# Cross-attention on eight cores: Wk laid out by quads of heads, Q's first block ahead of the keys' transposes, a third quad scaled on GpSimd

## Chip, cores and metric

The kernel runs on the 8 cores of one Trainium2 chip, each core with one element of the batch. The metric is the device time in microseconds of the slowest core. Before the change the median of three runs is 50.33 us.

## What is computed

Each core has x (112 x 512) and a context (375 x 512). The mask is all ones here, but it is applied. All data is float32.

```python
a = layer_norm(ctx, gamma, beta)
Q = heads(x @ Wq.T); K = heads(a @ Wk.T); V = heads(a @ Wv.T)      # 16 heads of 32
attn = softmax(where(mask, Q @ K.T * 32 ** -0.5, -inf))
out = x + tanh(gate) * (concat(attn @ V) @ Wo.T)
```

## The kernel before

Each engine has its own queue, and the order in each is written out by hand; they meet by semaphores only.

**Tiling.** The 375 keys are three chunks (128, 128, 119), held as z with keys on the partitions. The model's 512 columns are four blocks k of 128 (KB). The 16 heads are four quads q of four (Q): the 128 rows of one quad's K or Q fill the partitions. The last key column of zt (column S) holds beta, so that its projection comes out of the same products.

**Exact products.** Weights and normalised keys are split into a high part rounded to float32r and a low part, and `part3` multiplies high by high, high by low and low by high. For Wv the high part is made by ScalarE (`high_wv`) and the low part by VectorE (`low_wv`). For Wk and Wo the high part is made by GpSimd (`high_wk`, `high_wo`) and the low part by VectorE (`low_wk`, `low_wo`). The keys' high part is a scaled evacuation by ScalarE (`high_z`), the low part VectorE's (`low_z`). Q is projected in plain float32.

**Loads.** SP's queue (lines 173 to 187) has the two first chunks of keys, Wv's blocks 0 and 1, the last keys, Wv's blocks 2 and 3, xT, four blocks of Wq, four of Wk, Wo in two halves, and x. A block of Wk holds rows 128k to 128k + 127 of Wk.T with all 512 columns, that is, all four quads.

**TensorE.** Its order (lines 361 to 396): 58 warm-up products on zeros; the eight transposes of the first two chunks; the mask spread over the partitions; V of these two chunks for each k (`project_early_v`, 24 products); block 0 of Q; the four transposes of the last keys; blocks 1 to 3 of Q; keys of quads 0 and 1; scores of quad 0; keys of quad 2; scores of quad 1; and so on. Then come 48 transposes of the probabilities (`transpose_p`, 12 for each quad), two transposes of inverses, the products with V and the output projection.

The order of the waits in the keys' projection matters here. For each quad q the inner loop runs over k, and at quad 0 each k waits for its block of Wk (lines 258 to 277):

```python
def project_k(q, k):
    if q == 0:
        ...
        pe.wait_ge(zl_ready[k], 2)
        pe.wait_ge(wkl_dve, k + 1)
    ...
    cols = slice(128 * q, 128 * (q + 1))
    mm = part3(banks[:, K_BANKS[q], 0:SE], (wk_hi[:, k, cols], wk_lo[:, k, cols]), ...)
```

**Softmax.** VectorE takes the scores of a head out of their bank with the mask added and keeps the maximum (`maxima`, line 558); ScalarE takes the exponential with its sum (`exp`, line 445); VectorE inverts four sums (`inverses`, line 564). For the first `FIRST` quads GpSimd multiplies the probabilities with these inverses (`normalise_p`, line 674), which the quad's transposes wait for. For the other quads GpSimd spreads the inverses (`spread_inverses`), TensorE transposes them, and VectorE multiplies the attention's output (`scale_o`).

Of the kernel before, what the change touches and what calls it, by code (L numbers as in the profile page):

```python
# [5 lines left out]
F32 = mybir.dt.float32  # L6
# [15 lines left out]
DMA = 16  # L22


def build(nc, x, xT, ctx_in, mask, wqT, wkT, wvT, woT, small, out):
    T, D = x.shape
# [10 lines left out]

    FIRST = 2

# [6 lines left out]
    with ExitStack() as stack:  # L46
# [6 lines left out]
        xt, wq = sb("xt", [128, KB, T]), sb("wq", [128, KB, D])  # L53
        wk, wk_hi, wk_lo = sb("wk", [128, KB, D]), sb("wk_hi", [128, KB, D], F32R), sb("wk_lo", [128, KB, D], F32R)
        wv, wv_hi, wv_lo = sb("wv", [128, KB, D]), sb("wv_hi", [128, KB, D], F32R), sb("wv_lo", [128, KB, D], F32R)
# [42 lines left out]
        WARM_BANK = 2  # L98
        MASK_BANK = 3
        Q_BANK = 3  # L100
# [51 lines left out]
        @block.sync  # L152
        def _(sp):
            def load_block(dst, src, k, loaded):
                sp.dma_start(dst[:, k, :], src[128 * k:128 * (k + 1), :]).then_inc(loaded[k], DMA)  # L155

            def load_half_wo(half):
                blocks = slice(KB // 2 * half, KB // 2 * (half + 1))
                sp.dma_start(wo[:, blocks, :], woT.rearrange("(k p) n -> p k n", p=128)[:, blocks, :]).then_inc(wo_loaded[half], DMA)

            def load_keys(c):
                sp.dma_start(z[:, c, :], ctx_in[128 * c:128 * (c + 1), :]).then_inc(ctx_loaded[c], DMA)  # L162

            def load_last_keys():
                sp.dma_start(z[0:EVEN, C - 1, :], ctx_in[EARLY:EARLY + EVEN, :]).then_inc(ctx_loaded[C - 1], DMA)
                sp.dma_start(z[EVEN:KEYS[C - 1], C - 1, :], ctx_in[EARLY + EVEN:S, :]).then_inc(ctx_loaded[C - 1], DMA)  # L166

            def store(half):
                cols = slice(HALF * half, HALF * (half + 1))
                sp.wait_ge(y_ready, half + 1)  # L170
                sp.dma_start(out[:, cols], rows[:, half, :]).then_inc(out_stored, DMA)

            load_keys(0)
            load_keys(1)
            load_block(wv, wvT, 0, wv_loaded)
            load_block(wv, wvT, 1, wv_loaded)
            load_last_keys()
            load_block(wv, wvT, 2, wv_loaded)
            load_block(wv, wvT, 3, wv_loaded)
            sp.dma_start(xt[:, :, :], xT).then_inc(xt_loaded, DMA)  # L180
            for k in range(KB):
                load_block(wq, wqT, k, wq_loaded)
            for k in range(KB):
                load_block(wk, wkT, k, wk_loaded)
            load_half_wo(0)
            load_half_wo(1)
            sp.dma_start(rows[:, :, :], x.rearrange("t (h n) -> t h n", h=2)).then_inc(x_loaded, DMA)
            store(0)
            sp.wait_ge(out_stored, 2 * DMA)

        @block.tensor
        def _(pe):
# [53 lines left out]
            def project_q(k):  # L246

                if k == 0:

                    pe.wait_ge(mask_ready, 1)  # L250
                    pe.wait_ge(xt_loaded, DMA)
                pe.wait_ge(wq_loaded[k], DMA)
                for q in range(Q):
                    mm = nc.tensor.matmul(banks[:, Q_BANK, T * q:T * (q + 1)], wq[:, k, 128 * q:128 * (q + 1)], xt[:, k, :],  # L254
                                          start=(k == 0 and q == 0), stop=(k == KB - 1), skip_group_check=True)
                if k == KB - 1:
                    mm.then_inc(q_done, 1)

            def project_k(q, k):
                if q == 0:  # L260
                    if k == 0:
                        pe.wait_ge(bh_ready, 1)
                        pe.wait_ge(bl_ready, 1)
                    pe.wait_ge(zl_ready[k], 2)
                    pe.wait_ge(wkl_dve, k + 1)
                if k == 0:
                    if q < KB - 1:

                        pe.wait_ge(zl_ready[q], 2)
                    else:  # L270

                        pe.wait_ge(k_ready, 1)
                cols = slice(128 * q, 128 * (q + 1))
                mm = part3(banks[:, K_BANKS[q], 0:SE], (wk_hi[:, k, cols], wk_lo[:, k, cols]),
                           (zt_hi[:, k, :], zt_lo[:, k, :]), k == 0, k == KB - 1)
# [3 lines left out]
            def scores(q):  # L279

                pe.wait_ge(k_ready, q + 1)
                for g in range(PER_QUAD):
                    h = PER_QUAD * q + g
                    earlier = [m for m in range(h) if S_BANKS[m] == S_BANKS[h]]
                    if h == 0:
                        pe.wait_ge(q_ready, 1)

                        pe.wait_ge(v_ready, C - 1)
                        pe.wait_ge(zl_ready[KB - 1], 2)
                    if earlier:  # L290
# [70 lines left out]
            keep_busy(WARM_UP)  # L361
            pe.wait_ge(ident_ready, 1)
            transpose_z(0)
            transpose_z(1)
            spread_mask()
            for k in range(KB):
                project_early_v(k)
            project_q(0)
            transpose_z(2)
            for k in range(1, KB):  # L370
                project_q(k)
# [132 lines left out]
        def _(dve):  # L504
# [28 lines left out]

            def low_wk(k):
                dve.wait_ge(wkh_pool, k + 1)
                nc.vector.tensor_tensor(wk_lo[:, k, :], wk[:, k, :], wk_hi[:, k, :].bitcast(F32), ALU.subtract).then_inc(wkl_dve, 1)  # L536

# [8 lines left out]
            def add_beta_k(q):  # L546
# [3 lines left out]
                                        ALU.add).then_inc(k_ready, 1)  # L550

            def maxima(q):

                if q == 0:
                    dve.wait_ge(mask_ready, 1)
                dve.wait_ge(s_done, q + 1)
                for h in range(PER_QUAD * q, PER_QUAD * (q + 1)):
                    nc.vector.tensor_tensor_reduce(probs[:, h, 0:S], banks[0:T, S_BANKS[h], 0:S], mask_bias[:, :], -SCALE,  # L558
                                                   -SCALE * LEAST_MAX, ALU.add, ALU.min, nbias[:, h:h + 1]).then_inc(max_ready, 1)

            def inverses(q):
                heads = slice(PER_QUAD * q, PER_QUAD * (q + 1))
                dve.wait_ge(exp_ready, PER_QUAD * (q + 1))
                nc.vector.reciprocal(inverse[:, heads].unsqueeze(2), probs[:, heads, S:SE]).then_inc(inv_ready, 1)  # L564

# [47 lines left out]
            low_wk(1)  # L613
            low_wk(2)
            low_wk(3)
            add_beta_k(0)
            low_wo(0)
# [4 lines left out]
            maxima(1)  # L622
            inverses(0)
            low_wo(2)
            add_beta_k(3)
            maxima(2)
            inverses(1)
            low_wo(3)
            maxima(3)
            inverses(2)  # L630
            copy_pt(0, 1)
# [18 lines left out]
        def _(pool):  # L650
# [11 lines left out]

            def high_wk(k):
                pool.wait_ge(wk_loaded[k], DMA)
                nc.gpsimd.tensor_scalar(wk_hi[:, k, :], wk[:, k, :], 1.0, 1.0, ALU.mult, ALU.mult).then_inc(wkh_pool, 1)  # L665

# [29 lines left out]
            shift_keys(2)  # L696
            for k in range(KB):
                high_wk(k)
            for k in range(KB):
# [51 lines left out]
```

## Time and profile before

| | us |
|---|---|
| median of three runs | 50.33 (49.97 to 53.54) |
| the profiled execution | 49.81 |
| its span, first to last instruction, slowest core (core 3) | 47.9 |
| spans of the eight cores | 47.3 to 47.9 |
| TensorE busy | 42.9 (89% of the span) |
| VectorE busy | 31.3 (65%) |
| ScalarE busy | 24.4 (51%) |
| GpSimd busy | 15.6 (33%) |

Times inside the profile are microseconds from the start of the span, and of core 3 where no core is named. The profiled execution's time is 1.9 us more than its span, which is launch and finish around the instructions. In the rows, PE is TensorE's products and PEld its weight loads, DVE is VectorE, ACT ScalarE, POOL GpSimd, and SPq the queue of SyncE that issues the loads. Products overlap in their pipeline, so that a row's duration for several of them is less than the sum of their lengths. An `x32` in a float32 product counts two instructions for each of the 16 in the code. What an engine waited for before an instruction stands in brackets.

### The profile page before, as it was taken

What the parts mean: (1) busy time and instruction counts of PE and PEld (TensorE: products, weight loads), DVE (VectorE), ACT (ScalarE), POOL (GpSimd) and SP (SyncE); (2) the same over time, 40 slices, a digit from 0 to 9 for tenths busy, and PEclk for the clock granted to TensorE, in tenths of its full rate; (3) what the DMA queues carried; (4) which work ended last, traced back from release to release, by engine and by line L of the source; (5) the groups of instructions that cost most, each with busy time, mean ns of one, the idle gap of its engine ahead of it and who ended that gap; (6) DMA issues with size and microseconds to landing.
All of it is one profiled execution on the core that took longest, in us unless ns stands there. A gap on an engine that the chain in (4) does not pass through costs nothing.

```text
span 47.9 us, 1063 instructions; the slowest of 8 cores (47.3 to 47.9 us)
## 1 busy us (share of the span) xinstructions
PE 42.9 (89%) x389; PEld 35.5 (74%) x389; DVE 31.3 (65%) x89; ACT 24.4 (51%) x65; POOL 15.6 (33%) x31
## 2 busy tenths in 40 slices
PE   2999959999999995799999999999999999999600
PEld 2999736878889993589669397464788999989500
DVE  0009968799700099929369999999988784670510
ACT  0555029984064934000009959599999966440000
POOL 3300650000810589499400001996970200000000
PEclk9999999999999999999999999999999999999999
DMA  0499597999999999830000000000000000000042
GB/s 0 57 373 179 116 274 262 350 270 297 366 303 313 366 301 291 308 118 2 0 0 0 7 0 7 14 0 0 0 0 0 0 0 0 14 0 0 0 126 66
DMA packets 3381, 5.72 MB, mean 119 GB/s; under 512 B 489, under 2 KB 841, under 8 KB 3376
## 3 DMA queue, kind: packets, MB, share of 16 engines
q1 hardware_dynamic: 3102, 5.54, 39.3%
q10 hardware_dynamic: 274, 0.12, 1.0%
q8 instruction: 3, 0.05, 0.4%
q14 instruction: 2, 0.02, 0.1%
HBM read 5.43 MB, written 0.23 MB: 118 GB/s over the span
## 4 chain that ended last, share of the span: by engine, by line
PE 52%; DMA 17%; SPq 13%; DVE 8%; issue 2%; POOL 1%
DMA wk<-wkT 17%; PE banks L194 12%; PE banks L316 10%; PE banks L196 9%; PE banks L195 9%; SPq L155 9%; PE banks L295 7%; PE banks L340 5%; DVE wk_lo L536 5%; DVE zt_lo L531 2%; SPq L162 2%; POOL wk_hi L665 1%; DVE rows L588 1%; SPq L166 1%; SPq L180 1%
## 5 line engine op out<-in xcount | busy, mean ns | idle before, releaser
L445 ACT ACTIVATE probs<-probs,nbias 112x375 f32<-112x375 f32 x16 | 9.5, 598 | 7.8 <-DVE nbias L558 7.8
L558 DVE CUSTOM_DVE_ANT_0 probs<-banks,mask_bias 112x375 f32<-112x375 f32 x16 | 7.8, 539 | 0.4 <-PE banks L295 0.4
L674 POOL TENSOR_SCALAR probs<-probs,inverse 112x376 f32<-112x376 f32 x8 | 5.2, 663 | 6.8 <-DVE inverse L564 6.8
L194 PE MATMUL banks<-zt_hi,wk_hi 128*128 128x376 f32 x16 | 5.8, 366 | 0.8 <-DVE wk_lo L536 0.8
L358 PE MATMUL banks<-zeros 128*128 128x128 bf16 x58 | 5.0, 270 | 0.9 <-POOL zeros L684 0.9
L358 PEld LDWEIGHTS banks<-zeros 128*128 128x128 bf16 x58 | 4.8, 127 | 0.9 <-POOL zeros L684 0.9
L536 DVE TENSOR_TENSOR wk_lo<-wk,wk_hi 128x512 fp32r<-128x512 f32 x4 | 3.0, 788 | 3.8 <-POOL wk_hi L665 3.8
L195 PE MATMUL banks<-zt_lo,wk_hi 128*128 128x376 f32 x16 | 5.3, 334 | 0.0
L196 PE MATMUL banks<-zt_hi,wk_lo 128*128 128x376 f32 x16 | 5.3, 333 | 0.0
L653 POOL TENSOR_TENSOR rstd<-var_eps,minus_half 128x1 f32<-128x1 f32 (+1 forms) x3 | 2.3, 782 | 8.9 <-DVE var_eps L515 8.9
L316 PE MATMUL banks<-ident,probs 112*128 112x112 f32 (+1 forms) x48 | 5.1, 261 | 0.0
L316 PEld LDWEIGHTS banks<-ident,probs 112*128 112x128 f32 (+1 forms) x48 | 4.7, 140 | 0.4
L194 PEld LDWEIGHTS banks<-zt_hi,wk_hi 128*128 128x128 f32 x16 | 3.0, 187 | 2.7 <-issue 2.4
L507 DVE BATCH_NORM_STATS2 stats<-z 128x6 f32<-128x512 f32 (+1 forms) x3 | 2.1, 687 | 3.6 <-DMA z<-ctx_in 3.6
L569 DVE COPY probs_t<-banks 128x448 f32<-128x448 f32 (+1 forms) x6 | 3.7, 622 | 0.8 <-PE banks L316 0.4
L665 POOL TENSOR_SCALAR wk_hi<-wk 128x512 fp32r<-128x512 f32 x4 | 3.1, 799 | 3.0 <-DMA wk<-wkT 3.0
L254 PE MATMUL banks<-xt,wq 128*128 128x112 f32 x32 | 3.9, 274 | 0.0
L254 PEld LDWEIGHTS banks<-xt,wq 128*128 128x128 f32 x32 | 3.8, 192 | 0.1
L437 ACT ACTIVATE wv_hi<-wv 128x512 fp32r<-128x512 f32 x4 | 2.5, 629 | 2.5 <-DMA wv<-wvT 2.5
L295 PE MATMUL banks<-k_sb,q_sb 32*112 32x375 f32 x32 | 3.6, 519 | 0.0
L549 DVE TENSOR_SCALAR k_sb<-banks 128x375 f32<-128x375 f32 x4 | 2.4, 608 | 1.7 <-PE banks L196 1.7
L669 POOL TENSOR_SCALAR wo_hi<-wo 128x512 fp32r<-128x512 f32 x4 | 3.2, 817 | 0.7 <-DMA wo<-woT 0.6
(66 smaller groups left out, 80.8 us busy)
## 6 DMA issues: line engine op xcount, KB each, us to landing
wv<-wvT SPq DMA_DIRECT2D x4, 256.0 KB, 6.2
wq<-wqT SPq DMA_DIRECT2D x4, 256.0 KB, 8.1
wk<-wkT SPq DMA_DIRECT2D x4, 256.0 KB, 8.5
wo<-woT SPq DMA_DIRECT2D x2, 512.0 KB, 10.3
z<-ctx_in SPq DMA_DIRECT2D x2, 256.0 KB, 2.9
z<-ctx_in SPq DMA_DIRECT2D x1, 224.0 KB
xt<-xT SPq DMA_DIRECT2D x1, 224.0 KB, 7.2
rows<-x SPq DMA_DIRECT2D x1, 224.0 KB, 10.4
```

The costliest lines, as they stand in the source:

```text
L155: sp.dma_start(dst[:, k, :], src[128 * k:128 * (k + 1), :]).then_inc(loaded[k], DMA)
L194: nc.tensor.matmul(dst, lhs[0], rhs[0], start=first, stop=False)
L195: nc.tensor.matmul(dst, lhs[0], rhs[1], start=False, stop=False)
L196: return nc.tensor.matmul(dst, lhs[1], rhs[0], start=False, stop=last)
L254: mm = nc.tensor.matmul(banks[:, Q_BANK, T * q:T * (q + 1)], wq[:, k, 128 * q:128 * (q + 1)], xt[:, k, :], start=(k == 0 and q == 0), stop ...
L295: mm = nc.tensor.matmul(banks[0:T, S_BANKS[h], 0:S], q_sb[lanes, q, :], k_sb[lanes, q, :], start=True, stop=True)
L316: mm = nc.tensor.transpose(banks[0:WIDE[c], PT_BANKS[n], T * g:T * (g + 1)], probs[:, h, 128 * c:128 * c + WIDE[c]], ident[0:T, 0:T])
L358: nc.tensor.matmul(banks[:, WARM_BANK, 0:WARM_COLS], zeros[:, 0:128], zeros[:, :], start=True, stop=True)
L445: nc.scalar.activation(probs[:, h, 0:S], probs[:, h, 0:S], ACT.Exp, bias=nbias[:, h:h + 1], scale=-1.0, accum_out=probs[:, h, S:SE]).then_ ...
L536: nc.vector.tensor_tensor(wk_lo[:, k, :], wk[:, k, :], wk_hi[:, k, :].bitcast(F32), ALU.subtract).then_inc(wkl_dve, 1)
L558: nc.vector.tensor_tensor_reduce(probs[:, h, 0:S], banks[0:T, S_BANKS[h], 0:S], mask_bias[:, :], -SCALE, -SCALE * LEAST_MAX, ALU.add, ALU. ...
L674: nc.gpsimd.tensor_scalar(probs[:, h, :], probs[:, h, :], inverse[:, h:h + 1], 1.0, ALU.mult, ALU.mult).then_inc(norm_ready, 1)
```

## The change

There are three parts. **Wk by quads:** the host reorders Wk.T so that block q of the input holds the columns of quad q for all four k side by side. SP loads, GpSimd rounds and VectorE completes Wk by quads, and `project_k(q, k)` waits once, at k = 0, for block q. VectorE's `add_beta_k(0)` moves ahead of `low_wk(3)`. **Q's block 0:** `project_q(0)` moves ahead of the keys' transposes, and on SP's queue xT and Wq's block 0 move ahead of Wv. The mask's bank is no longer Q's, so that the wait for the mask's evacuation goes from `project_q` to `scores`. **GpSimd:** `FIRST` is 3, so that quad 2 is scaled there too and only quad 3's inverses are transposed; `inverses(q - 1)` stands between the second and the third maximum of quad q.

```diff
@@ tiles, banks
-    FIRST = 2
+    FIRST = 3
...
-        wk, wk_hi, wk_lo = sb("wk", [128, KB, D]), sb("wk_hi", [128, KB, D], F32R), sb("wk_lo", [128, KB, D], F32R)
+        wk, wk_hi, wk_lo = sb("wk", [128, Q, D]), sb("wk_hi", [128, Q, D], F32R), sb("wk_lo", [128, Q, D], F32R)
...
-        MASK_BANK = 3
+        MASK_BANK = 2
@@ SyncE
             load_keys(0)
             load_keys(1)
+            sp.dma_start(xt[:, :, :], xT).then_inc(xt_loaded, DMA)
+            load_block(wq, wqT, 0, wq_loaded)
             load_block(wv, wvT, 0, wv_loaded)
             load_block(wv, wvT, 1, wv_loaded)
             load_last_keys()
             load_block(wv, wvT, 2, wv_loaded)
             load_block(wv, wvT, 3, wv_loaded)
-            sp.dma_start(xt[:, :, :], xT).then_inc(xt_loaded, DMA)
-            for k in range(KB):
+            for k in range(1, KB):
                 load_block(wq, wqT, k, wq_loaded)
-            for k in range(KB):
-                load_block(wk, wkT, k, wk_loaded)
+            for q in range(Q):
+                load_block(wk, wkQ, q, wk_loaded)
@@ TensorE, project_q
                 if k == 0:
-
-                    pe.wait_ge(mask_ready, 1)
                     pe.wait_ge(xt_loaded, DMA)
@@ TensorE, project_k
                     pe.wait_ge(zl_ready[k], 2)
-                    pe.wait_ge(wkl_dve, k + 1)
                 if k == 0:
+                    pe.wait_ge(wkl_dve, q + 1)
...
-                cols = slice(128 * q, 128 * (q + 1))
-                mm = part3(banks[:, K_BANKS[q], 0:SE], (wk_hi[:, k, cols], wk_lo[:, k, cols]),
+                cols = slice(128 * k, 128 * (k + 1))
+                mm = part3(banks[:, K_BANKS[q], 0:SE], (wk_hi[:, q, cols], wk_lo[:, q, cols]),
@@ TensorE, scores
                         pe.wait_ge(v_ready, C - 1)
+                        pe.wait_ge(mask_ready, 1)
@@ TensorE, the order
             pe.wait_ge(ident_ready, 1)
+            project_q(0)
             transpose_z(0)
             transpose_z(1)
             spread_mask()
             for k in range(KB):
                 project_early_v(k)
-            project_q(0)
+            project_q(1)
             transpose_z(2)
-            for k in range(1, KB):
+            for k in range(2, KB):
                 project_q(k)
@@ VectorE, maxima
                 for h in range(PER_QUAD * q, PER_QUAD * (q + 1)):
+                    if q > 0 and h == PER_QUAD * q + 2:
+                        inverses(q - 1)
@@ VectorE, the order
             low_wk(2)
+            add_beta_k(0)
             low_wk(3)
-            add_beta_k(0)
...
             maxima(1)
-            inverses(0)
...
             maxima(2)
-            inverses(1)
...
             maxima(3)
-            inverses(2)
@@ host
-        "wkT": np.asarray(L0_xattn_Wk).T,
+        "wkQ": np.asarray(L0_xattn_Wk).T.reshape(KB, 128, KB, 128).transpose(2, 1, 0, 3).reshape(D, D),
```

SP's queue, from its start: z are the keys, wv, wq, wk and wo the weights. First before, then after.

```order
L162 DMA z<-ctx_in 128x512 x2
L155 DMA wv<-wvT 128x512 x2
L165 DMA z<-ctx_in 112x512
L166 DMA z<-ctx_in 7x512
L155 DMA wv<-wvT 128x512 x2
L180 DMA xt<-xT 128x448
L155 DMA wq<-wqT 128x512 x4
L155 DMA wk<-wkT 128x512 x4
L159 DMA wo<-woT 128x2x512 x2
```

```order
L163 DMA z<-ctx_in 128x512 x2
L176 DMA xt<-xT 128x448
L156 DMA wq<-wqT 128x512
L156 DMA wv<-wvT 128x512 x2
L166 DMA z<-ctx_in 112x512
L167 DMA z<-ctx_in 7x512
L156 DMA wv<-wvT 128x512 x2
L156 DMA wq<-wqT 128x512 x3
L156 DMA wk<-wkQ 128x512 x4
L160 DMA wo<-woT 128x2x512 x2
```

The load of xT and one block of wq have moved ahead of all of wv; from wk on the positions in bytes are the same.

TensorE's queue from the warm-up products (zeros) to the first products of the keys (wk_hi): L215 and L217 are the transposes of the keys, L254 the projection of Q, L224 and L226 that of V, of which the first row stands here and 11 more like it (high and low parts in turn) are left out by taking two pieces. Before:

```order
L358 MATMUL banks<-zeros 128x128 x58
L215 MATMUL banks<-ident,z 128x128 x8
L201 MATMUL banks<-mask_row,ones 112x375
L224 MATMUL banks<-wv_hi,zt_hi 128x512 x2
```

```order
L254 MATMUL banks<-xt,wq 128x112 x4
L215 MATMUL banks<-ident,z 128x119 x4
L254 MATMUL banks<-xt,wq 128x112 x12
L194 MATMUL banks<-zt_hi,wk_hi 128x376
```

After:

```order
L359 MATMUL banks<-zeros 128x128 x58
L254 MATMUL banks<-xt,wq 128x112 x4
L217 MATMUL banks<-ident,z 128x128 x8
L203 MATMUL banks<-mask_row,ones 112x375
L226 MATMUL banks<-wv_hi,zt_hi 128x512 x2
```

```order
L254 MATMUL banks<-xt,wq 128x112 x4
L217 MATMUL banks<-ident,z 128x119 x4
L254 MATMUL banks<-xt,wq 128x112 x8
L196 MATMUL banks<-zt_hi,wk_hi 128x376
```

Four products of Q stand in front of the first transposes, and one block fewer stands after the last keys' transposes.

VectorE's queue around the maxima of quad 1 (L558 and L568) with the reciprocals of quad 0's sums. Before, from the last maximum:

```order
L558 ISA probs,nbias<-banks,mask_bias 112x375
L558 ISA nbias 112x1
L564 RECIPROCAL inverse<-probs 112x4
L544 TENSOR_TENSOR wo_lo<-wo,wo_hi 128x512
L549 TENSOR_SCALAR k_sb<-banks 128x375
L558 ISA probs,nbias<-banks,mask_bias 112x375
```

After, from the second maximum:

```order
L568 ISA probs,nbias<-banks,mask_bias 112x375
L568 ISA nbias 112x1
L557 RECIPROCAL inverse<-probs 112x4
L568 ISA probs,nbias<-banks,mask_bias 112x375
L568 ISA nbias 112x1
L568 ISA probs,nbias<-banks,mask_bias 112x375
L568 ISA nbias 112x1
L546 TENSOR_TENSOR wo_lo<-wo,wo_hi 128x512
L551 TENSOR_SCALAR k_sb<-banks 128x375
```

The reciprocals stand two maxima earlier, and the same holds for the next two quads.

## Rows read from the trace of the kernel before

**Rows 1.** Chain that ended last, 7.6 to 17.4 us: start, duration, what.

```profile
7.69 8.30 DMA wk<-wkT
...
16.07 0.63 POOL wk_hi L665
...
16.73 0.69 DVE wk_lo L536
```

**Rows 2.** TensorE at the keys' projection: timeline, then the page's group.

```profile
17.88 0.41 PE L194 MATMUL banks<-zt_hi,wk_hi 128*128 128x376 f32 x1
...
20.18 0.41 PE L194 MATMUL banks<-zt_hi,wk_hi 128*128 128x376 f32 x1 [0.26 <-DVE wk_lo L536]
...
23.51 0.90 PE L295 MATMUL banks<-k_sb,q_sb 32*112 32x375 f32 x8
...
L194 PE MATMUL banks<-zt_hi,wk_hi 128*128 128x376 f32 x16 | 5.8, 366 | 0.8 <-DVE wk_lo L536 0.8
```

**Rows 3.** Timeline of TensorE, 0.9 to 15 us: start, duration, line, what.

```profile
0.93 5.00 PE L358 MATMUL banks<-zeros 128*128 128x128 bf16 x58 [0.93 <-POOL zeros L684]
...
6.37 1.53 PE L215 MATMUL banks<-ident,z 128*128 128x128 f32 x8 [0.45 <-DVE z L520]
...
8.12 0.74 PE L224 MATMUL banks<-wv_hi,zt_hi 128*128 128x512 f32 x2
...
13.82 1.04 PE L254 MATMUL banks<-xt,wq 128*128 128x112 f32 x8
14.69 0.57 PE L215 MATMUL banks<-ident,z 119*128 119x119 f32 x4
```

**Rows 4.** Loads (issue; to landing, cores 3 and 1), core 1's scores.

```profile
2.11 0.43 SPq L155
...
wv<-wvT SPq DMA_DIRECT2D x1, 256.0 KB, 6.2
...
wv<-wvT SPq DMA_DIRECT2D x1, 256.0 KB, 6.6
...
1.17 0.42 SPq L162
...
z<-ctx_in SPq DMA_DIRECT2D x2, 256.0 KB, 2.9
...
L295 PE MATMUL banks<-k_sb,q_sb x32: 473/519/565, 23.2 to 32.2; 32*112 32x375 f32 x32
```

**Rows 5.** Timeline of ScalarE, 6.8 to 8.4 us.

```profile
6.86 0.63 ACT L437 ACTIVATE wv_hi<-wv 128x512 fp32r<-128x512 f32 x1 [2.37 <-DMA wv<-wvT]
...
7.57 0.84 ACT L432 ACTIVATE zt_hi<-banks,small_sb 128x256 fp32r<-128x256 f32 x2
```

**Rows 6.** Two stretches, each engine busy; last the DMA share and GB/s.

```profile
4.80:6.00 1.20, 1.13 (x21) 0.95 (x18) 1.13 (x5) 0.00 (x0) 0.79 (x2) 1.00 0.57 118
...
9.60:20.00 10.40, 9.78 (x61) 8.27 (x59) 6.55 (x17) 5.04 (x12) 4.32 (x6) 1.00 1.02 315
```

**Rows 7.** Timeline of the softmax and the transposes, 32 to 40 us.

```profile
32.80 2.60 POOL L674 TENSOR_SCALAR probs<-probs,inverse 112x376 f32<-112x376 f32 x4 [0.46 <-DVE inverse L564]
...
34.15 0.54 DVE L558 CUSTOM_DVE_ANT_0 probs<-banks,mask_bias 112x375 f32<-112x375 f32 x1
...
34.43 5.08 PE L316 MATMUL banks<-ident,probs 112*128 112x112 f32 x48
...
35.09 0.17 DVE L564 RECIPROCAL inverse<-probs 112x4 f32<-112x4 f32 x1
...
39.34 0.35 PE L325 MATMUL banks<-ident,row_inv 112*128 112x112 f32 x2
```

**Rows 8.** Warm-up in two stretches; the first transposes on core 4.

```profile
1.00:4.00 3.00, 3.00 (x30) 3.00 (x31) 0.41 (x1) 1.49 (x4) 0.47 (x4) 1.00 0.70 202
4.40:5.80 1.40, 1.40 (x28) 1.35 (x25) 1.30 (x7) 0.10 (x1) 0.59 (x2) 1.00 0.85 82
...
7.47 1.21 PE L215 MATMUL banks<-ident,z 128*128 128x128 f32 x6 [1.79 <-DVE z L520]
```

More of the change, by code:

```diff
@@ L22, with build @@
 DMA = 16
-def build(nc, x, xT, ctx_in, mask, wqT, wkT, wvT, woT, small, out):
+def build(nc, x, xT, ctx_in, mask, wqT, wkQ, wvT, woT, small, out):
     T, D = x.shape
@@ L532, in low_z, with low_wk @@
                                                zt_hi[:, k, keys].bitcast(F32), ALU.mult, ALU.subtract).then_inc(zl_ready[k], 1)
-            def low_wk(k):
-                dve.wait_ge(wkh_pool, k + 1)
-                nc.vector.tensor_tensor(wk_lo[:, k, :], wk[:, k, :], wk_hi[:, k, :].bitcast(F32), ALU.subtract).then_inc(wkl_dve, 1)
+            def low_wk(q):
+                dve.wait_ge(wkh_pool, q + 1)
+                nc.vector.tensor_tensor(wk_lo[:, q, :], wk[:, q, :], wk_hi[:, q, :].bitcast(F32), ALU.subtract).then_inc(wkl_dve, 1)
             def low_wv(k):
@@ L550, in add_beta_k, with inverses @@
                                         ALU.add).then_inc(k_ready, 1)
+            def inverses(q):
+                heads = slice(PER_QUAD * q, PER_QUAD * (q + 1))
+                dve.wait_ge(exp_ready, PER_QUAD * (q + 1))
+                nc.vector.reciprocal(inverse[:, heads].unsqueeze(2), probs[:, heads, S:SE]).then_inc(inv_ready, 1)
             def maxima(q):
@@ L557, in maxima @@
                 for h in range(PER_QUAD * q, PER_QUAD * (q + 1)):
+                    if q > 0 and h == PER_QUAD * q + 2:
+                        inverses(q - 1)
                     nc.vector.tensor_tensor_reduce(probs[:, h, 0:S], banks[0:T, S_BANKS[h], 0:S], mask_bias[:, :], -SCALE,
                                                    -SCALE * LEAST_MAX, ALU.add, ALU.min, nbias[:, h:h + 1]).then_inc(max_ready, 1)
[L561 to L564, printed above, removed]
             def copy_pt(q, c):
@@ L661, in shift_keys, with high_wk @@
                                         ALU.mult).then_inc(shift_ready, 1)
-            def high_wk(k):
-                pool.wait_ge(wk_loaded[k], DMA)
-                nc.gpsimd.tensor_scalar(wk_hi[:, k, :], wk[:, k, :], 1.0, 1.0, ALU.mult, ALU.mult).then_inc(wkh_pool, 1)
+            def high_wk(q):
+                pool.wait_ge(wk_loaded[q], DMA)
+                nc.gpsimd.tensor_scalar(wk_hi[:, q, :], wk[:, q, :], 1.0, 1.0, ALU.mult, ALU.mult).then_inc(wkh_pool, 1)
             def high_wo(k):
@@ L696, in _ @@
             shift_keys(2)
-            for k in range(KB):
-                high_wk(k)
+            for q in range(Q):
+                high_wk(q)
             for k in range(KB):
```

## The prediction

> **What bounds the kernel now.** I read the chain of waits first. From SP's issues it goes through one transfer, the first block of Wk (issued at 7.69, 8.30 us on its way), then GpSimd's rounding at 16.07 and VectorE's low part at 16.73 [rows 1]. So until about 17.4 us the end is set by data. Next the rows of TensorE where the keys are projected [rows 2]: the first product starts at 17.88, the stream is broken twice (0.8 us of waiting for wk_lo in the group of that line, and about as much again in restarting), runs dense from 20.18, and the first scores start at 23.51. Those 24 products take 0.17 us each when dense (the 18 of them from 20.18 take 3.33 us up to the scores, restart included), that is 8 x 0.51 plus 0.15 of changeover = 4.25 us of the 5.63 that they occupy. 1.4 us is stall. After 23.51 TensorE has no wait worth a name until the output projection, so a shift of the first scores is a shift of the end.
>
> Then the front of TensorE [rows 3]: the warm-up products end at 5.93, the keys' transposes start at 6.37, the early V products at 8.12, Q's block 0 at 13.82, the last keys' transposes at 14.69. V takes 13.82 - 8.12 = 5.70 us, one block of Q 14.69 - 13.82 = 0.87 us, the four late transposes and Q's other three blocks 17.88 - 14.69 = 3.19 us up to the first key product.
>
> **Part 1: Wk by quads.** No transfer, byte or instruction is added; a quad of heads now needs one block of Wk where it needed all four. The first key product needs low part 1 (16.73 + 0.69 = 17.42 by [rows 1]) and then nothing of Wk for 12 products. The 1.4 us of stall goes if TensorE reaches the keys no earlier than the late keys' low parts are there. Quad 1 needs low part 2 some 2 us later, quad 3's comes behind the first beta addition on VectorE but is needed after two further quads and two sets of scores, over 5 us later. Worth between 0 (if TensorE arrives late by as much) and 1.4 us; taken at 1.4, less what part 2 makes TensorE late.
>
> **Part 2: Q's block 0 in front.** This is an in-order queue: the eight transposes, the mask, and with them ScalarE's rounding and all of V, now stand behind the landing of xT and Wq's block 0. On SP's queue both are moved past all of Wv and the last keys: they are the third and fourth large transfer, 480 KB after the two blocks of keys. In the kernel before, the 512 KB in that place (two blocks of Wv) had landed at 2.11 + 6.2 = 8.3 us on the profiled core, and at 2.11 + 6.6 = 8.7 on core 1 [rows 4]. With 32 KB less I take 8.2 and 8.6. The warm-up ends at 5.93: TensorE idles 2.3 us, where it idled 0.4. From there:
> - Q's block 0: 8.25 + 0.87 = 9.12.
> - Transposes at the late ones' pace: four take 0.57 with the 0.27 of the last one's own length, so 0.1 from one to the next. The fifth, after which the first block can be evacuated, ends near 9.12 + 0.4 + 0.3 = 9.85. ScalarE's scaled copy is 0.46 of latency (two took 0.84 from 7.57 [rows 5]), so V starts at about 10.4, 2.3 us late. Wv's block 0 lands 256 KB later, at the 315 GB/s of the dense stretch [rows 6] 0.8 us, so 9.0; rounding it takes 0.63 [rows 5], done 9.7: not the last one.
> - V at the pace of before: 10.4 + 5.7 = 16.1. Each rounding of Wv has its block by then (the second at 9.8, the last near 12.8, one block being 0.8 us).
> - The late transposes and the other three blocks of Q: 16.1 + 3.19 = 19.3. The last keys' statistics are read by VectorE 2.3 us later than before too, normalised near 16.5, needed at 17.0: hidden, with 0.5 us to spare. Low part 1 of Wk has been there since 17.4. The mask's evacuation, which scores wait for now, is past for 10 us: nothing.
> - 24 key products at 4.25: first scores at 23.55.
>
> Before: 23.51. So on the profiled core the two parts cancel: +2.3 late at V, -0.87 for Q's block, which no longer stands behind V, -1.4 of stall. But this sum hangs on the landing of Wq's block 0, where it hung on Wk's. Core 1, with that place of the queue landing 0.4 later, comes to 23.9; there the scores start at 23.2 now [rows 4], and the slowest core of the eight started at 23.5. The time is the slowest core's, so I take +0.4, and +0.05 because V in the trace was covered a little better by VectorE than it will be with the last keys' statistics in its way. Bounds for the pair: Wq's block 0 cannot be worth more than landing by the warm-up's end, then the first scores are bound by Wk's low part 1 and the late keys at 17.4 to 18.4 and start at 22.0, which is -1.5; on the other side the third transfer has rows of 118 GB/s around 5 us [rows 6], and if three first transfers of new tensors each met such a stretch (0.7 us lost in 1.2) the sum is +0.4 + 0.7 = +1.1.
>
> A rule to weigh. In the trace, the stretch from 4.8 to 6.0 us moves 118 GB/s and the long one 315 [rows 6]. The Trainium skill's page "DMA: Bandwidth & Descriptors", section "Measured (HBM→SBUF, 128 partitions, SWDGE, issued from GpSimd)", says that two cores that stream from one HBM domain get about 358 GB/s each. By it, an estimate, 492 kB would take 1.4 us after the keys' landing at 1.17 + 2.9 = 4.1 [rows 4], land at 5.5, and Q's block 0 would cost nothing: 48.8 us. The rows of this kernel put the same bytes at 8.3, so the rule is not followed here in the first 8 us, and the sum stays by the rows.
>
> **Part 3: the third quad scaled on GpSimd.** GpSimd gets four products of 0.65 (four took 2.60 [rows 7]) and loses one small copy. The reciprocals move up by two maxima, 35.09 - 34.15 = 0.94 us. Then quad 1's scaling runs 31.87 to 34.47 (32.80 less 0.93), quad 2's reciprocals stand at 34.15, and its scaling runs 34.47 to 37.07. TensorE wants quad 2 after 24 of 48 transposes: 34.43 + 24 x 0.106 = 36.97. So it waits about 0.2 us with the crossing. It saves one of two transposes of inverses, 0.1 to 0.15 (the two take 0.35). A reciprocal inside the maxima delays two of them by 0.09, and their exponentials do not wait for that. Net +0.05; from -0.15 (no wait at all) to +0.6 (GpSimd's first product of each set is the long one, and two sets in a row may run slower).
>
> **Sum.** +0.45 + 0.05 = +0.5 us. The profiled execution took 49.81 with a span of 47.9, 1.9 outside it. So 50.3 for it; its time is 0.5 under the median of the three runs, 50.33, and a median of the new kernel goes with the latter: 50.8. That is +1%, inside the 2% that a measurement of this kernel can tell from no change.
>
> **Rivals.**
> 1. The clock falls in the new gap (slower). The same warm-up product takes 100 ns from 1 to 4 us (30 in 3.0) and 50 ns from 4.4 to 5.8 (28 in 1.4) [rows 8]: these are the 1.2 and the 2.4 GHz level (the column of the granted clock reads 1.00 in both). Before it rose the engine had run warm-up products since 0.93. The Trainium skill ("TensorE: Matmul & The Clock Gate", section "What's actually happening") has the low level as the default and activity as what releases it; the one rise that these rows show agrees. After the change TensorE idles 2 to 2.7 us at 5.9 to 8.6, then runs Q, transposes and V with a pause in between. If one core of eight falls, and stays low for as long as at the start, from 0.93 to past 4.0, some 3.2 us, it loses half of it, 1.6 us, nearly all on the path: 52.4. A second such stretch makes 54. For it: on the profiled core the gap is five times the one of before. Against it: on core 4 the transposes start after an idle time of 1.79 us already [rows 8], and that core is no longer than the others. It decides from one core falling.
> 2. The early loads run slower still, since xT, Wq and Wv each begin in the poor stretch: Wq's block 0 lands near 9.3, and the time is 51.5. For it: 118 GB/s exactly where a new tensor begins. Against: that stretch may be one of time, not of tensors.
> 3. The early loads run better: the small xT takes the poor stretch and Wq's block 0 lands near 7.3. Then V is bound by Wv's first block, and the scores come 0.9 earlier than in my sum: 49.9; at the bound of part 2, 48.8. For it: the two blocks of keys land 2.9 us after issue [rows 4].
> 4. The new layout gives nothing, since the keys wait for something else than Wk: the late low parts of the keys. Then up to 1 us of stall stays, 51.8. Little speaks for it: these come 0.5 us ahead of need in my sum.
>
> **Numbers.** Forecast 0.54, clock 0.16, slower loads 0.11, better loads 0.15, layout without gain 0.04. Faster by over 2% (under 49.3) is only half of the better loads: 0.07. Slower by over 2% (over 51.3): clock 0.16, most of the slower loads 0.09, half of the last 0.02: 0.27. The rest, 0.66, is within. The forecast's own range is 50.1 to 51.3; with the better loads down to 49.8 and the clock's up to 52.8, some 2 in 10 is left out.
>
> **What would show it.** Right: the transposes of keys start near 9.1 and V near 10.4; Q's second block near 16.1; the key products run 24 in a row without a wait for wk_lo, from about 19.2; the chain of waits goes through Wq's or Wv's transfer and not Wk's; quad 2's transposes wait some 0.2 us for GpSimd. Wrong: a first scores row under 23.0 or over 24.5 on the slowest core, V products at twice 0.23 us (clock), or a wait for wk_lo that stays.

## The result, and the profile after

The changed kernel took 51.6 us (median of four, 51.53 to 51.76). The ratio to the kernel before is 1.028 with a 95% interval of 1.019 to 1.038: slower, where 50.8 and +1% was forecast; whether by more than 2% the interval leaves open. In 35 of the 41 executions of the kernel before listed with their cores, in 38 of 45 of the kernels below that also have V ahead of Q, and in none of the 27 with Q in front, whole pairs of cores ran at a mean clock of 0.86, which takes 4 us and hides all else (over all executions on the third chip below, the medians are 53.9 us before and 51.6 after), so such executions are left out of the ratio and of the times below, and such cores out of every mean and count.

The spans and clocks of the profiled execution already say what happened. From the view of the cores:

```profile
core 2: 49.8 us, clock 0.961
core 3: 47.6 us, clock 1.000
core 5: 47.9 us, clock 1.000
core 6: 49.8 us, clock 0.959
core 7: 47.5 us, clock 1.000
```

Six cores are at 47.5 to 48.0 us, as all eight were before (47.3 to 47.9). Two are at 49.8, with a lower mean clock, and the time is theirs. The page of the slowest core, 6, has the place of it (the second row is the granted clock in 40 slices of the span):

```profile
span 49.8 us, 1062 instructions; the slowest of 8 cores (47.5 to 49.8 us)
...
PEclk9999998558999999999999999999999999999997
...
L254 PE MATMUL banks<-xt,wq 128*128 128x112 f32 x32 | 5.0, 314 | 2.2 <-DMA wq<-wqT 2.2
```

The slices are 1.24 us wide. The digits are 9 but for 8, 5, 5, 8 in the four slices from 7.5 to 12.4 us. Here are the front of TensorE's timeline on core 6, and then the same rows of core 7, which kept its clock (start, duration, what). Core 6:

```profile
8.40 2.02 PE L254 MATMUL banks<-xt,wq 128*128 128x112 f32 x8 [2.22 <-DMA wq<-wqT]
10.21 1.74 PE L217 MATMUL banks<-ident,z 128*128 128x128 f32 x8
...
12.18 0.73 PE L226 MATMUL banks<-wv_hi,zt_hi 128*128 128x512 f32 x2
```

Core 7:

```profile
7.54 1.12 PE L254 MATMUL banks<-xt,wq 128*128 128x112 f32 x8 [1.82 <-DMA wq<-wqT]
8.50 1.04 PE L217 MATMUL banks<-ident,z 128*128 128x128 f32 x8
...
9.84 0.74 PE L226 MATMUL banks<-wv_hi,zt_hi 128*128 128x512 f32 x2
```

On both, Q's block 0 waits for Wq in front of everything, as the order says. On core 7 the eight products of Q and the eight transposes take 7.54 to 9.84; on core 6 they take 8.40 to 12.18, 3.78 us for 2.30. The clock stands in the rows of the stretches from 8.2 to 11.6 us, where the last three numbers are the granted clock, the DMA share and the GB/s. Core 6:

```profile
8.20:11.60 3.40, 3.20 (x15) 3.23 (x16) 0.75 (x2) 0.64 (x2) 0.00 (x0) 0.50 1.02 301
```

Core 7:

```profile
8.20:11.60 3.40, 3.39 (x22) 2.67 (x21) 2.05 (x5) 2.88 (x7) 0.00 (x0) 1.00 1.00 298
```

TensorE is busy for 3.20 and 3.39 of 3.40 us, but core 6 does 15 products at 0.50 (1.2 GHz) where core 7 does 22 at 1.00 (2.4 GHz). What this costs is read at the first product of the keys. On core 6 it is at

```profile
20.87 0.42 PE L196 MATMUL banks<-zt_hi,wk_hi 128*128 128x376 f32 x1
```

From the first product of Q to it are 12.47 us (12.56 on core 2, the other core that fell), where the six cores that kept the clock take 10.97 to 11.00. So the low clock costs 1.5 us; the rest of the 1.8 to 2.3 us by which these two spans are longer is that Q's block started late on them.

The chain of waits on core 6, in order of time, goes through it:

```profile
2.11 6.15 DMA wq<-wqT
...
8.40 2.02 PE banks L254 x8
10.42 1.54 PE banks L217 x8
...
12.24 5.79 PE banks L226 x24
```

The transfer of Wk that was in the chain of before [rows 1] is gone from it, and that of Wq's block 0 has come in. Idle time ahead of Q's block does not sort the cores: it is 2.22 and 2.01 us on the two that fell, 2.04 on core 5 and 0.51 to 1.82 on the other five.

Two further things stand in core 7's timeline. The keys' projection, answering to [rows 2]:

```profile
18.54 0.42 PE L196 MATMUL banks<-zt_hi,wk_hi 128*128 128x376 f32 x1
...
22.82 0.90 PE L296 MATMUL banks<-k_sb,q_sb 32*112 32x375 f32 x8
```

From the first key product to the first scores it is 4.28 us, on all eight cores the same to 0.01, where core 3 took 5.63 before. No product waits for wk_lo. And the transposes of the probabilities, where [rows 7] had 48 in one piece:

```profile
33.74 1.31 PE L317 MATMUL banks<-ident,probs 112*128 112x112 f32 x12
...
35.48 3.64 PE L317 MATMUL banks<-ident,probs 112*128 112x112 f32 x36 [0.42 <-POOL probs L676]
```

They break after 12. From the first of them to the first product with V it is now 5.40 us (5.54 on core 4, 5.40 or 5.41 on the others), where it was 5.20 on all eight cores before (34.43 to 39.63 on core 3).

### The profile page after: what moved, and what is told of

Read it like the earlier page. It is cut to its first block, busy times and chain, and to the rows that moved or that the text cites. A ratio compares the mean times of both kernels' runs of the same rounds, so it can differ in the third digit from the quotient of the medians.

```text
span 49.8 us, 1062 instructions; the slowest of 8 cores (47.5 to 49.8 us)
## 1 busy us (share of the span) xinstructions
PE 43.4 (87%) x388; PEld 37.3 (75%) x388; DVE 32.4 (65%) x89; ACT 24.0 (48%) x65; POOL 17.4 (35%) x34
## 3 DMA queue, kind: packets, MB, share of 16 engines
q1 hardware_dynamic: 3102, 5.54, 38.2%
## 4 chain that ended last, share of the span: by engine, by line
PE 54%; DVE 22%; DMA 12%; SPq 2%; POOL 2%; issue 1%; DVEq 0%
DVE probs L568 13%; DMA wq<-wqT 12%; PE banks L226 12%; PE banks L254 9%; PE banks L317 7%; PE banks L196 5%; PE banks L341 5%; DVE wo_lo L546 5%; PE banks L198 5%; PE banks L197 5%; PE banks L217 4%; POOL probs L676 2%; DVE k_sb L551 2%; PE banks L296 2%; SPq L163 2%
## 5 line engine op out<-in xcount | busy, mean ns | idle before, releaser
L676 POOL TENSOR_SCALAR probs<-probs,inverse 112x376 f32<-112x376 f32 x12 | 7.6, 650 | 7.9 <-DVE inverse L557 7.8
L568 DVE CUSTOM_DVE_ANT_0 probs<-banks,mask_bias 112x375 f32<-112x375 f32 x16 | 7.9, 534 | 0.4 <-PE banks L296 0.4
L254 PE MATMUL banks<-xt,wq 128*128 128x112 f32 x32 | 5.0, 314 | 2.2 <-DMA wq<-wqT 2.2
L254 PEld LDWEIGHTS banks<-xt,wq 128*128 128x128 f32 x32 | 4.7, 225 | 2.5 <-issue 2.4
L533 DVE SCALAR_TENSOR_TENSOR zt_lo<-banks,small_sb,zt_hi 128x256 fp32r<-128x256 f32 (+1 forms) x8 | 3.0, 407 | 2.1 <-ACT zt_hi L434 2.1
L434 ACT ACTIVATE zt_hi<-banks,small_sb 128x256 fp32r<-128x256 f32 (+1 forms) x8 | 2.9, 419 | 2.8 <-PE banks L217 2.8
L538 DVE TENSOR_TENSOR wk_lo<-wk,wk_hi 128x512 fp32r<-128x512 f32 x4 | 3.5, 901 | 1.1 <-POOL wk_hi L667 1.1
L542 DVE TENSOR_TENSOR wv_lo<-wv,wv_hi 128x512 fp32r<-128x512 f32 x4 | 2.7, 684 | 1.9 <-ACT wv_hi L439 1.9
## 6 DMA issues: line engine op xcount, KB each, us to landing
rows<-x SPq DMA_DIRECT2D x1, 224.0 KB, 11.1
```

The costliest lines, as they stand in the source:

```text
L676: nc.gpsimd.tensor_scalar(probs[:, h, :], probs[:, h, :], inverse[:, h:h + 1], 1.0, ALU.mult, ALU.mult).then_inc(norm_ready, 1)
```

## The experiments

Twelve runs were made in four groups on three chips. Each execution gives eight cores. The table has the mean span in us of the undisturbed cores (mean clock at least 0.985, their number in brackets), and how many fell: a mean clock of 0.95 to 0.98 and a span near 50 us. The stretch at 1.2 GHz itself is seen on the three fallen cores that were profiled, all of the changed kernel. The others are taken for the same by their mean clock: 3.4 us at half clock in 49.8 us make 0.966, an estimate from core 6 above. Means are compared on one chip only.

| kernel | mean span | fallen |
|---|---|---|
| first chip: before | 47.88 (47) | 3 |
| gap_in_before | 47.97 (14) | 4 |
| bridge_gap | 48.07 (32) | 0 |
| q_front_only | 48.32 (25) | 7 |
| quads_only | 47.2 (37) | 0 |
| second chip: before | 48.29 (55) | 1 |
| gap_filled | 48.47 (32) | 0 |
| third_quad_only | 48.56 (21) | 1 |
| bridge_two_quads | 48.08 (32) | 0 |
| quads_longer_warmup | 47.30 (40) | 0 |
| third chip: before | 47.92 (61) | 1 |
| after_again | 48.07 (47) | 8 |
| quads_again | 47.11 (28) | 0 |
| quads_warm_again | 47.21 (50) | 0 |
| wo_low_early | 48.03 (32) | 0 |

One of the 37 cores of `quads_only` took 52.1 us at a mean clock of 1.0, in an execution that was not profiled; without it the mean is 47.1. Why it did is not known.

### Is it the clock, and is it the gap?

**bridge_gap** puts work into the gap of the changed kernel:

```diff
             pe.wait_ge(ident_ready, 1)
+            pe.wait_ge(xt_loaded, DMA)
+            keep_busy(16)
             project_q(0)
```

> The changed kernel with 16 more warm-up products between xT's landing and the wait for Wq's block 0, so that TensorE idles about 1 us less before Q. Theory 1 (the clock falls to 1.2 GHz on some cores in the gap between the warm-up and Q's block 0, and that alone makes the kernel slower): no core falls, all spans 47.4 to 48.1, ratio to the kernel before 0.99 to 1.00. Theory 2 (the late transposes and V, that is the loads, are what costs): ratio stays 1.02 to 1.03 and spans of 49.5 and more remain.

It took 49.87 to 50.53 us (median 50.44), and no core of 32 fell. The spans are 47.2 to 48.7 us, wider than the 47.4 to 48.1 expected. The kernel before took 50.07, 50.88 and 50.94 in its three executions on that chip in which no core fell; the bridged kernel's median is 0.99 of the middle one and 1.01 of the best. So the bridge takes the loss away and makes no gain. Here is core 7's timeline, with 16 products in the gap:

```profile
7.48 1.05 PE L359 MATMUL banks<-zeros 128*128 128x128 bf16 x16 [1.23 <-DMA xt<-xT]
8.37 1.10 PE L254 MATMUL banks<-xt,wq 128*128 128x112 f32 x8
...
10.64 0.74 PE L226 MATMUL banks<-wv_hi,zt_hi 128*128 128x512 f32 x2
```

V starts at 10.64, 0.8 later than on core 7 of the changed kernel, and still the whole takes 1.2 us less than the 51.6 of that one. So the late start of V is not what costs. With two later kernels that hold the same bridge (below) none of 96 cores fell, against 16 of 88 in the two groups of the changed kernel. On one and the same chip it is none of 32 against 7 of 32 (`bridge_gap`, `q_front_only`) and none of 32 against 8 of 56 (`wo_low_early`, `after_again`); each of these pairs differs besides in work behind the gap only.

**gap_in_before** makes the gap without the change:

```diff
             pe.wait_ge(ident_ready, 1)
+            pe.wait_ge(wv_loaded[1], DMA)
             transpose_z(0)
```

> The kernel before with one wait more: TensorE waits for Wv's block 1 (landed at 7.6 to 8.7 us) ahead of the first transposes. No load, layout or order changes. Theory 1 (clock): 1 to 3 cores of 8 show a stretch at 1.2 GHz from about 8 us and spans of 49.5 to 50, ratio 1.03 to 1.05. Theory 2 (loads moved): no core falls; V starts 1.5 us later but the stall of 1.4 us at the keys takes it up, ratio 1.00 to 1.01.

Of 20 cores to go by, four fell, with 49.7 to 50.1 us, and two more went to a mean clock of 0.933 and 51 us. No load, layout or order has changed here. The kernel before had 3 of 50 on that chip. The other 14 are at 47.97, 0.1 over the kernel before, so the delay of V by itself is swallowed by the keys' stall. There is no ratio for the whole kernel.

**gap_filled** is the same wait with 16 warm-up products in the gap, once Wv's block 0 is there:

```diff
             pe.wait_ge(ident_ready, 1)
+            pe.wait_ge(wv_loaded[0], DMA)
+            keep_busy(16)
+            pe.wait_ge(wv_loaded[1], DMA)
             transpose_z(0)
```

> The kernel before with the same wait for Wv's block 1 ahead of the transposes, but 16 warm-up products put into the gap once Wv's block 0 is there. Theory 1 (the clock falls because of the idle gap): no core with a stretch at 1.2 GHz, undisturbed cores as in the unfilled gap, 47.9 to 48.1. Rival (the late start itself, or the wait on a transfer, is what brings the low clock): 1 in 4 or 5 cores still shows it, with 49.7 to 50.

No core fell; 32 are to go by. Their spans are 0.2 over the kernel before on this chip. The wait on the transfer is still there, so it is TensorE's idleness in it and not the wait. This pair stands on two chips (`gap_in_before` on the first, `gap_filled` on the second), where the pairs named above are each on one.

**after_again** is the changed kernel once more, beside others:

> The changed kernel as it is, beside the two that follow. If the clock is the cause: in each execution 1 to 3 cores of 8 with a mean clock of 0.96 to 0.97 and a span of 49.5 to 50, the others 47.4 to 48.2; ratio 1.02 to 1.04.

Its median is 51.57 us. Fallen cores stand in six of its seven executions, 8 in all with 49.6 to 50.2 us, and one more at 0.934 with 51.5. The one execution without took 50.03 us, and the 47 undisturbed cores are 0.15 over the kernel before. In the profiled one, Q's block 0 on core 0, which fell (the idle time ahead of it in brackets):

```profile
8.22 1.78 PE L254 MATMUL banks<-xt,wq 128*128 128x112 f32 x8 [1.92 <-DMA wq<-wqT]
```

And on core 3, which did not:

```profile
8.84 1.12 PE L254 MATMUL banks<-xt,wq 128*128 128x112 f32 x8 [2.98 <-DMA wq<-wqT]
```

Core 0 idled 1.92 us and fell, core 3 idled 2.98 and kept its clock. Again the length of the idle time alone does not say which core falls. On this core 0 and on cores 2 and 6 above the granted clock falls between 8.2 and 8.6 us, within 0.3 us of the start of Q's block, and is at 1.00 again by 12.0.

### What the three parts are worth without the clock

**quads_only** is the kernel before with Wk by quads and the moved beta addition:

```diff
             for k in range(KB):
-                load_block(wk, wkT, k, wk_loaded)
+                load_block(wk, wkQ, k, wk_loaded)
...
-                    pe.wait_ge(wkl_dve, k + 1)
                 if k == 0:
+                    pe.wait_ge(wkl_dve, q + 1)
...
             low_wk(2)
+            add_beta_k(0)
             low_wk(3)
-            add_beta_k(0)
```

> The kernel before with Wk by quads alone (and the first beta addition ahead of Wk's fourth low part), Q and the loads where they were. Theory 1: the stall at the keys goes and nothing takes its place, the first scores start at 22.1 to 22.4 on the profiled core, ratio 0.97 to 0.98. Rival: the late keys' low parts (17.4 to 18.4 us) or GpSimd's parts of Wo stand in its place, ratio 0.99 to 1.00. If the layout itself were what costs: over 1.01.

The two of its executions that count took 49.45 and 49.49 us, where the kernel before took 50.07, 50.88 and 50.94. Its keys' projection on core 2, to be read beside [rows 2]:

```profile
17.82 0.41 PE L194 MATMUL banks<-zt_hi,wk_hi 128*128 128x376 f32 x1
...
22.10 0.90 PE L295 MATMUL banks<-k_sb,q_sb 32*112 32x375 f32 x8
```

The first scores are at 22.10, 1.4 us earlier than on core 3 before, and the span is 46.6. But in the same execution core 3's transposes started at 7.91, its keys at 19.23 and its scores at 23.51, and its span is 47.9. With the stall gone, a late start of the first transposes comes through to the end. The mean gain is 0.8 us (0.65 with the core of 52.1) and the best execution's 0.6: the mechanism is right, and the size short of what I gave, 49.45 / 50.07 = 0.99 for 0.97 to 0.98. **quads_again** repeated it:

> Wk by quads alone: undisturbed cores 0.5 to 0.8 us under those of the kernel before, ratio 0.975 to 0.99. If one core in an execution keeps its late transposes, the slowest is at 47.7 and not at 46.6.

The mean of the cores that count is 0.8 us below that of the kernel before again. There is no time of the whole kernel. The spread shows in the profile: the scores start at 22.06 to 23.14 us on its six undisturbed cores, where they started at 22.89 to 23.51 on the eight of the kernel before, and the transposes ahead of them start at 6.37 to 7.52.

**quads_longer_warmup** and **quads_warm_again** (`WARM_UP = 70` for 58):

> Wk by quads alone with 70 warm-up products for 58, so that the gap ahead of the keys' transposes is 0.7 us shorter. It should keep the mean span of 47.2 of Wk by quads alone, with no core at 1.2 GHz for a stretch: 49.3 to 49.5 us, ratio 0.97 to 0.98 to the kernel before. If the longer warm-up delays the transposes instead: mean span 47.4 to 47.7.

> Wk by quads alone with 70 warm-up products: as with 58, ratio 0.975 to 0.99, and no core whose clock falls for a stretch. Over the 48 and more core executions of the shorter warm-up some falls are to be expected, as in the kernel before (4 in 144).

The three executions that count on the second chip took 49.43, 49.56 and 51.09 us, beside one of 51.28 of the kernel before there. In that of 51.09 one core has a span of 49.2: its first block of Wk was 10.72 us on its way, for 8.30 in [rows 1], so that its keys start at 20.51. The mean spans are 47.30 and 47.21, near those of the shorter warm-up (47.11 on the third chip). No core of 90 fell, but of 64 with the shorter one none did either, so that the longer warm-up protects is not shown. On the third chip no execution of either kernel counts, and the ratio over them, 0.998 (0.992 to 1.004), says nothing of what the undisturbed cores gain: 47.21 for 47.92.

**q_front_only** has Q's block 0 and its loads in front, and nothing else (the edit in part):

```diff
+            sp.dma_start(xt[:, :, :], xT).then_inc(xt_loaded, DMA)
+            load_block(wq, wqT, 0, wq_loaded)
             load_block(wv, wvT, 0, wv_loaded)
...
+            project_q(0)
             transpose_z(0)
```

> The kernel before with Q's block 0 and its loads in front alone; Wk by rows, two quads on GpSimd. Theory 1: the clock falls on 1 to 3 cores, ratio 1.02 to 1.03 as with all three parts, since the keys are reached at 19 us and find low part k of Wk there each time; so Wk by quads gains nothing beside it. Rival: without the quads the stall at the keys comes on top, ratio 1.04 to 1.05.

Seven cores fell, and the execution in which none did took 50.61 us. The undisturbed spans are 48.32, 0.4 over the kernel before. The keys do not find their low parts each time. Core 4:

```profile
20.50 0.41 PE L195 MATMUL banks<-zt_hi,wk_hi 128*128 128x376 f32 x1 [0.22 <-DVE wk_lo L537]
...
21.51 0.41 PE L195 MATMUL banks<-zt_hi,wk_hi 128*128 128x376 f32 x1 [0.26 <-DVE wk_lo L537]
...
24.26 0.90 PE L295 MATMUL banks<-k_sb,q_sb 32*112 32x375 f32 x8
```

The first key product stands at 19.00, so that the scores are 5.26 us behind it for 4.28 with Wk by quads; on the eight cores it is 4.41 to 5.26. Both effects are there: the clock falls on some cores, and the stall at the keys stays, so that the layout is worth 0.1 to 1.0 us beside Q in front.

**third_quad_only**, three quads on GpSimd and the earlier reciprocals on the kernel before:

```diff
-    FIRST = 2
+    FIRST = 3
...
+                    if q > 0 and h == PER_QUAD * q + 2:
+                        inverses(q - 1)
```

> The kernel before with three quads scaled on GpSimd alone. Theory: quad 2's transposes wait 0.2 to 0.4 us for GpSimd, one transpose of inverses less gives 0.1 back; spans of undisturbed cores 0.1 to 0.3 above those of the kernel before. Rival: the earlier reciprocals help, spans the same or 0.1 below.

The spans are 0.27 over those of the kernel before. **bridge_two_quads** takes that part back out of the bridged kernel:

> The changed kernel with the 16 bridging products and with two quads on GpSimd again (reciprocals after the maxima). If the third quad costs 0.2 us: mean span 47.8 to 47.9 where the bridged kernel has 48.07. If it costs nothing: 48.0 to 48.1. No core's clock falls.

With two quads the bridged kernel is 0.21 under the kernel before on its chip; with three it was 0.19 over it on the other. By these means the third quad costs 0.3 to 0.4 us. By the letter of the expectation, 48.08 would mean that it costs nothing; but that number was set against a mean of another chip, and the means also hold how early each core starts. The stages behind the first scores settle it. Core 7 with two quads:

```profile
34.35 5.08 PE L316 MATMUL banks<-ident,probs 112*128 112x112 f32 x48
39.55 2.52 PE L340 MATMUL banks<-probs_t,v 128*32 128x112 f32 x96
```

From the first transpose to the first product with V it is 5.19 to 5.21 us on all cores, where it is 5.40 to 5.42 in `third_quad_only` and 5.39 to 5.41 in `bridge_gap`; ahead of it 10.9 us from the scores and behind it 8.3 to 8.4 are the same in all three. So 0.2 us are the third quad's, and the rest of the 0.3 to 0.4 comes ahead of the scores, which the third quad does not reach. The cost does not come as I had worked it out. The break is after 12 transposes, ahead of quad 1. The row of core 7 names GpSimd's scaling for the wait, and yet that had started its second set at 31.43 and was done with quad 1 by about 34. Three timelines of core 7 of the changed kernel tell more. GpSimd's:

```profile
31.43 5.03 POOL L676 TENSOR_SCALAR probs<-probs,inverse 112x376 f32<-112x376 f32 x8 [0.64 <-DVE inverse L557]
```

VectorE's:

```profile
28.85 0.94 DVE L546 TENSOR_TENSOR wo_lo<-wo,wo_hi 128x512 fp32r<-128x512 f32 x1
...
32.18 0.93 DVE L546 TENSOR_TENSOR wo_lo<-wo,wo_hi 128x512 fp32r<-128x512 f32 x1
33.03 0.54 DVE L568 CUSTOM_DVE_ANT_0 probs<-banks,mask_bias 112x375 f32<-112x375 f32 x1
```

ScalarE's:

```profile
34.81 0.52 ACT L453 ACTIVATE probs_t<-banks 128x448 f32<-128x448 f32 x1
```

The last two low parts of Wo take 0.94 and 0.93 us on VectorE beside GpSimd's scaling, where the same two took 0.66 and 0.67 before; there each had started 0.18 ahead of the scaling, which then took 2.59 for a quad. They are prolonged by 0.27 each, so the last maxima, the exponentials behind them and ScalarE's first copy of transposed probabilities are half a microsecond late. (From the first transpose to the start of that copy it is 34.81 - 33.74 = 1.07 us, for 0.58 on cores 3 and 7 before.) That copy ends at 34.81 + 0.52 = 35.33 and, by the program, frees the bank that the 13th transpose writes. **wo_low_early** moves these two low parts ahead of GpSimd's scaling in the bridged kernel:

```diff
             low_wo(1)
+            low_wo(2)
+            low_wo(3)
             add_beta_k(2)
             maxima(1)
-            low_wo(2)
             add_beta_k(3)
             maxima(2)
-            low_wo(3)
             maxima(3)
```

> The bridged kernel (three quads on GpSimd) with VectorE's low parts 3 and 4 of Wo moved ahead of the maxima of quad 1, so that they no longer stand beside GpSimd's scaling. Theory: these two took 0.94 us beside GpSimd where they took 0.67 in the kernel before, which made the last maxima, the 14th exponential and ScalarE's first copy of transposed probabilities 0.5 us late, and TensorE waits 0.6 us after 12 transposes for that copy. Now all take 0.65 to 0.70, the break after 12 transposes is 0 to 0.2 us, from the first transpose to the first product with V it is 5.1 to 5.2 us for 5.4. Rival (TensorE waits there for GpSimd's scaling itself, as the row of the wait says): the break stays at 0.6.

VectorE on core 7:

```profile
26.52 1.89 DVE L548 TENSOR_TENSOR wo_lo<-wo,wo_hi 128x512 fp32r<-128x512 f32 x3
```

TensorE:

```profile
34.68 1.31 PE L317 MATMUL banks<-ident,probs 112*128 112x112 f32 x12
36.15 3.64 PE L317 MATMUL banks<-ident,probs 112*128 112x112 f32 x36 [0.16 <-ACT probs_t L455]
```

Three low parts take 1.89, 0.63 each, and GpSimd's quad 2.25 us where it was 2.68. The wait after 12 transposes is 0.16 for 0.42, put down to ScalarE now, and from the first transpose to the first product with V it is 5.1 us for 5.4, on all eight cores. The 0.6 of the expectation is the same wait in the rows of the weight loads, 0.61 before and 0.34 here. So the theory holds in the main and the rival falls. The whole gained next to nothing (0.11 over the kernel before on its chip, where the bridged kernel had 0.19 on its own): the maxima of quad 1 start later for it, and the scores up to the transposes take 11.1 us where they took 10.9.

## Why the prediction was wrong

The step that failed is in part 2: TensorE's idle time ahead of Q's block was priced by its length alone, and what it does to the clock stood at nothing in the sum. The first rival had that term nearly as it came: one core of eight falls, half speed for some 3.2 us, 1.6 us lost, 52.4. It got 0.16 and should have got most. Measured, one to three cores of eight fell in ten of the eleven executions, for some 3.4 us, and lost 1.5 us. Two things misled me. I weighed the clock by one core, number 4, that had held it through 1.79 us; but the time is that of the slowest of eight cores, and at 16 fallen cores of 88 ten of the eleven executions have one. And the idle time's length was the wrong measure, as cores 0 and 3 above show. The rival's price was right, 1.5 us for 1.6. It started from a forecast that was 0.8 too high by the one execution in which no core fell (50.03), and so came out at 52.4 for 51.6. Of the signs named for being wrong, the first scores past 24.5 came (25.15 us on core 6); V's products at half speed did not: by the time V started, at 12.18, the clock was back, and it was Q's block and the transposes that ran slow.

*What bounds the kernel.* Right: the chain through Wk's first block. Its 4.25 us for 24 dense products (8 x 0.51 + 0.15 is 4.23) measured 4.28.

*Part 1.* Right in mechanism, and 1.4 us at the scores on a core whose start was early. I did not see that the stall also hid the spread of the cores: alone the part is worth 0.8 us in the mean and 0.6 between the best executions.

*Part 2.* The landing of Wq's block 0 spreads more than the 8.2 to 8.6 I took. Q's block starts at 7.47 to 8.40 us in the first profile of the changed kernel and at 7.79 to 8.84 in that of `after_again`, and V on the cores that kept the clock 2.3 us later, at 9.76 to 10.35 and 10.08 to 11.13, for 10.4. TensorE's gap is 0.5 to 3.0 us for 2.3. The sum of parts 1 and 2 was +0.45; with the clock kept the mean span is 0.2 under the kernel before (**bridge_two_quads**). How much of the difference is the landing, and how much that I took the slowest core, is not shown.

*The loads of the first 8 us.* The rows had it right: in the profiles of the changed and the bridged kernels Q's block started nowhere before 7.25 us, where the estimate weighed against them had its data at 5.5.

*Part 3.* +0.05 forecast and 0.2 measured, inside its bounds, but with the mechanism wrong: that it fell inside them is luck. Quad 2's transposes never waited for GpSimd. What I priced, the scaling's length, was not what counted; VectorE's work beside it was. The Trainium skill has the mechanism on the page "SBUF — State Buffer", section "Who interferes with whom": an instruction of VectorE with two inputs in SBUF contends with one of GpSimd that reads SBUF, and the order of issue decides which of the two is blocked. The low part of Wo has two such inputs. The trace agrees in what VectorE takes, 0.67 us begun ahead of GpSimd's set and 0.93 begun in the middle of it. GpSimd's set of four instructions pays in both cases, 2.59 and 2.68 us for 2.25.

*Rivals 2 to 4.* In the two profiles of the changed kernel Q's block starts at 7.47 to 8.84, so Wq's block 0 came neither near 9.3 nor, but on the earliest cores, near 7.3. The layout did what the forecast says. With the clock kept the changed kernel is at 50.03 in its one execution and 0.15 over the kernel before in the mean span, which is the forecast's "within 2%".

## What to carry to other kernels

Before moving a wait to the head of TensorE's queue, ask of every core what the engine does in the new gap; if the answer is nothing, some core may pay for it at 1.2 GHz. Here 16 products on zeros, issued once an earlier transfer had landed, held the clock on all 96 cores, at a mean span 0.19 over the kernel before for 0.15 without them. A stall that is taken away uncovers what it hid: measure all cores, since a difference between them that cost nothing then sets the time. And where work moves in time on GpSimd, list what VectorE reads from SBUF beside it.

Of the executions that count, those of Wk by quads with Q and the loads left where they were are the fastest: four of five took 49.4 to 49.6 us, with either warm-up, against 50.07 for the best of the kernel before on the first chip, 50.0 to 50.5 for the bridged kernel with the early low parts on the third, and 51.6 with the change.

## What I had not expected of the hardware

Idle times of 2 to 3 us ahead of Q's block did not bring the low clock in order of their length: 1.92 us with and 2.98 without in one execution, 2.01 with and 2.04 without in another. What tells them apart stays open here. Of the kernel before 5 cores of 170 fell too; in its profile the idle time ahead of the transposes is at most 1.79 us.

The row of a wait named GpSimd for 0.42 us that ScalarE's copy released. The transpose waits for both, and the engine named had been done for a microsecond.
